# A graph network block on one core: node tiles and convolution moved into the steps of the edge-sorting loop

## The chip, the cores and the metric

The kernel runs on one core of one Trainium2 chip. The metric is the device time of one execution in microseconds. Before the change it is 5445.8 us, the median of 3 runs (5443.65 to 5456.67).

Engines are called PE (TensorE), DVE (VectorE), ACT (ScalarE), POOL (GpSimd) and SP (SyncE). Each works through its own instructions in program order and waits for the others by semaphores. SP issues the plain DMAs, POOL the indirect ones.

## The reference, cut to what matters

Three branches work on 6250 nodes with 256 features and 206250 edges: a message-passing layer over the edges, a mixer that works on every node row, and a mixture of experts at the end. The change touches these parts:

```
# edge branch, for each edge
h  = silu(edge_attr @ fc_w1 / sqrt(8)); h = silu(h @ fc_w2 / 8)
wA, wB, wC, wD = split(h @ fc_w3 / 8)            # "radial products", 4 x 64
es, ev = ys[dst], yv[dst]                        # ys = xs @ w1_s / 8, yv likewise, per node
mid = products of w, es, ev and edge_sh
ns  = segment_sum(mid, src); deg = segment_sum(1, src)
# mixer branch, for each node row (kernel positions of the convolutions off the centre fall on padding)
h = logmap0(proj(layernorm(x))) @ w_qkv[2]       # 256 -> 768 channels, the "convolution"
h = relu(batchnorm(h))                           # mean and variance over all nodes
t = h; s = pointwise(depthwise(t))
q, k, v per group of 32; norm over all 1536 channels; linear attention
fx = out @ w_res
```

## The kernel before, in words

A program of seven phases. Each is a block in which all engines start and at whose end all meet.

**phase_nodes.** The node ids of all edges (128 x 1616) are loaded and cut to bucket numbers (49 buckets of 128 nodes). Each bucket's count of edges "at or above" is one instruction over all of them: DVE does 25 (L318), ACT 23 (L404). DVE then takes the moments of 49 node tiles of 128 rows (L324). PE sums the counts over the partitions (L442), and a chain of small DVE instructions, each of which waits for the last ("tally", L327 to L352), makes the start of each bucket and the plan of the gather's windows. Then follow, tile by tile, normalizing on DVE (L394) and ACT (L419), transposes on PE (L453), copies (L386, L424), the projection (L462) and its copy (L430), and stores to y_d and sc_d. The transposed tiles stay in the on-chip memory hT (region_c).

**phase_convolve.** 13 chunks of 512 nodes, each with 6 output tiles of 128 channels: two matmuls (L513), a copy (L529), the batch statistics (L543), a store to conv_d. POOL clears the accumulator (L502).

**phase_sort.** 101 steps of 16 edge tiles of 128 edges, in two halves (h = 0, 1) of 8 tiles. A step has 8 places j. For each half:

- *hots*, DVE: node id cut into bucket and lane (L759, L760), one-hot of the bucket `hi` (L764) and of the lane `lo` (L769).
- *ranks*, PE: position of each edge in its bucket, by one matmul with a triangle (L1022) and one for each of the 8 tiles (L1024); *degrees* (L1033).
- *places*, DVE: rank plus base (L779, L781), times the one-hot (L784), reduced (L786), and the index written (L791), which waits until the scatters of the half's indices in the step before have landed.
- *first, second*: two products on PE (L999, L1004), each followed by a Silu on ACT (L894, L899).
- *stage*, PE (L1013): the radial products of two edge tiles, 2 logical matmuls (4 instructions) of 128 x 128 by 128 x 256 with zeros in half the weight rows. One stage for each place j, by turns into bank_w[0], which ACT drains, and bank_w[1], which DVE drains.
- *scaled*: rows of the sorted edge table out of the bank: ACT (L921, L922) on even j, DVE (L803, L806) on odd j. *meta*, ACT (L909 to L911): further columns of the rows.
- *scatter*, POOL (L733): one indirect DMA for each of the 16 tiles of a step. It waits for the indices and meta at slots 0 and 8, and for the rows' engine at each even slot.

One tile of the **mixer** goes beside two steps: it has 16 places, one for each j of the two steps. Place 0 and 1: transposes on PE (L1048), with ACT's copies (L943) at 1 and 2; 2 and 3: pointwise product (L1057), with copies at 3 and 4; squares on ACT (L933) at 3 and 5; keys and values on DVE (L815, L816) at 5, a sum (L857) at 6; the roots on ACT (L953, L954, with a table load) at 6; *factor* on DVE (L822 to L830) at 7; reciprocals on DVE (L863) at 8, 9, 10; ReLU of the next tile on ACT (L928) at 8 and 9; *attention* on DVE (L837, L838, L843) at 11; transposes on PE (L1063) at 12, ACT's copy (L959) at 13; residual product (L1069) and a square (L962) at 14; ACT's copy (L966) at 15. 49 tiles take the first 98 steps.

What sets the order is the text: each engine runs `step`, a list of these pieces by j, and after the pieces of the sort at a j come those of the mixer at that j:

```
for j in range(HALF):                            # PE
    if j == 1: mlp1(1, ..); ranks(1, ..); degrees(1, ..)
    if j == 2: mlp2(2 * i + 1)
    if j == 5: mlp1(0, ..); ranks(0, ..); degrees(0, ..)
    if j == 6: mlp2(2 * i + 2)
    stage(...)                                   # for place j + 1
    mixer(t, HALF * half + j)
```

SP loads each half's node ids, attributes and harmonics for the next step when the pieces that read them are done, loads the mixer's next tile and stores its last.

**phase_gather** (L1270, L1166 and others), combine, residual and experts follow; the change leaves them as they are.

Of the kernel before, what the change touches and what calls it, by code (L numbers as in the profile page):

```python
# [32 lines left out]
P = 128  # L33
N = 6250
# [191 lines left out]
def phase_nodes(nc, e):  # L226

    io, ar, st = e.io, e.arena, e.stat
    ar.reset()
    e.wq, e.bn_gb, e.wq_ld = ar.take(2, CH), ar.take(2, NCH), e.sem("wq_ld")  # L230
    wy = ar.take(2, D)
    above, bias = ar.take(NB), ar.take(NB)
    count, wins, first, jump = ar.take(NB + 1), ar.take(NB), ar.take(NB), ar.take(NB)
    step_no, plan = ar.take(TP), ar.take(3, TP)
    past = ar.take(TP, NB)
    ones = ar.take(P)
    xn = ar.take(G7, D)
    hin = ar.take(G7, D)
    xnT = ar.take(G7, 2, P)
    ysc = ar.take(G7, 2, D)  # L240
    pack = Arena(ysc.rearrange("p a b c -> p (a b c)"), 2 * G7 * D)
    every = pack.take(NTE).bitcast(I32)
    bucket = pack.take(NTE // 2).bitcast(BF16)
    flag = [every.bitcast(BF16)[:, n * NTE:(n + 1) * NTE] for n in range(2)]
    flag_a = [xnT.rearrange("p a b c -> p (a b c)")[:, n * NTE // 2:(n + 1) * NTE // 2].bitcast(BF16) for n in range(2)]
    bst = ar.take(NT, 6)
    mean, var = ar.take(NT), ar.take(NT)
    s1, s2, q, l1, l2, sq, ser, msk, e2 = (ar.take(NT) for _ in range(9))
    rstd, ascale, norm = st[:, 0], st[:, 1], st[:, 2]
    ident = e.ident  # L250
    PARTS = ((0, 16), (16, 32), (32, 44), (44, NT))
    x_v = io["x"].rearrange("(t p) d -> p t d", p=P)
    x_ld, w_ld = [e.sem(f"x_ld{g}") for g in range(len(PARTS))], e.sem("wy_ld")
    id0, id1 = e.sem("ident0"), e.sem("ident_ready")
    src_ld, bk, cnt_d, cnt_a, tot = (e.sem(n) for n in (
        "src_all_ld", "buckets", "counted_dve", "counted_act", "bucket_totals"))
    BY_ACT = range(1, 24)
    BY_DVE = range(24, NB)
    bs_done, v, a = e.sem("bn_done"), e.sem("nodes_vec"), e.sem("nodes_act")
    xn_rdy, hin_rdy, t_done, xnT_rdy, hT_rdy = (e.sem(n) for n in (  # L260
        "xn_ready", "hin_ready", "node_transposed", "xnT_ready", "hinT_ready"))
    y_done, ysc_rdy = e.sem("y_done"), e.sem("ysc_ready")
    st_y = e.stored
    bank_x = [(e.banks[0], e.banks[1], e.banks[6])[r] for r in ROT]
    bank_h = [(e.banks[4], e.banks[5], e.banks[7])[r] for r in ROT]
    bank_y = [e.banks[2 + k % 2] for k in range(G7)]
    Y_AGO = (1, 2, 2, 2, 2, 2, 2)

    with nc.Block() as block:
        @block.sync  # L270
        def _(sp):
            sp.dma_start(every, io["src"].rearrange("h p t -> (h p t)").rearrange("(q n) -> q n", q=P)
                         ).then_inc(src_ld, 16)
            sp.dma_start(wy, io["w_nodes"]).then_inc(w_ld, 16)
            for g, (lo, end) in enumerate(PARTS):
                sp.dma_start(e.acc[:, :].rearrange("p (t h d) -> p t h d", h=2, d=D)[:, lo:end, 1], x_v[:, lo:end, :]
                             ).then_inc(x_ld[g], 16)

            sp.dma_start(e.wq, io["w_qkv"][2].rearrange("(k p) c -> p k c", p=P)).then_inc(e.wq_ld, 16)
            for n, name in enumerate(("bn_g", "bn_b")):  # L280
                sp.dma_start(e.bn_gb[:, n], io[name]).then_inc(e.wq_ld, 16)
            sp.wait_ge(bk, 25)
            sp.dma_start(e.plan_d.rearrange("k (p c) -> p k c", p=P), plan).then_inc(w_ld, 16)

            def each(it):
                for k in range(G7):
                    sp.wait_ge(ysc_rdy, G7 * it + (k + 1))
                    sp.dma_start(e.y_d[bass.ds(it * (G7 * P) + k * P, P), :], ysc[:, k, 0]).then_inc(st_y[k], 16)
                    sp.dma_start(e.sc_d[bass.ds(it * (G7 * P) + k * P, P), :], ysc[:, k, 1]).then_inc(st_y[k], 16)
            steps(sp, NT // G7, each)  # L290
            for k in range(G7):
                sp.wait_ge(st_y[k], 32 * (NT // G7))
            sp.wait_ge(w_ld, 32)

        @block.gpsimd
        def _(pool):
            pool.memset(ident[:], 0.0).then_inc(id0, 1)
            pool.memset(ones, 1.0)
            pool.iota(bias.bitcast(I32), pattern=[[1, NB]], base=0, channel_multiplier=0)
            pool.iota(step_no.bitcast(I32), pattern=[[1, TP]], base=0, channel_multiplier=TP).then_inc(id0, 1)  # L300
            pool.wait_ge(id0, 2)
            pool.affine_select(out=ident[:], in_=ident[:], compare_op=ALU.not_equal, fill=1.0, base=0,
                               pattern=[[-1, P]], channel_multiplier=1).then_inc(id1, 1)

        @block.vector
        def _(dve):
            link = linker(dve, v)
            tally = linker(dve, bk)
            bstf = bst.rearrange("p a b -> p (a b)")
            dve.wait_ge(id1, 1)  # L310
            tally(dve.tensor_scalar(bias, bias.bitcast(I32), -1.0, 0.5, ALU.mult, ALU.add))
            tally(dve.tensor_copy(step_no, step_no.bitcast(I32)))
            dve.wait_ge(src_ld, 16)
            tally(dve.tensor_scalar(every, every, 7, None, ALU.logical_shift_right))
            tally(dve.tensor_copy(bucket, every))
            for n, b in enumerate(BY_DVE):
                free(dve, cnt_d, n - 1)
                dve.tensor_scalar(flag[n % 2], bucket, float(b), None, ALU.is_ge, ALU.add,  # L318
                                  accum_out=above[:, b:b + 1]).then_inc(cnt_d, 1)
            dve.memset(above[:, 0:1], float(NTE)).then_inc(cnt_d, 1)  # L320
            for g, (lo, end) in enumerate(PARTS):
                dve.wait_ge(x_ld[g], 16)
                with dve.Fori(lo, end) as i:
                    dve.bn_stats(col(bstf, 6 * i, 6), raw(e, i)).then_inc(bs_done, 1)  # L324

            dve.wait_ge(cnt_a, len(BY_ACT))
            tally(dve.tensor_scalar(above[:, 1:24], above[:, 1:24], 0.5, 0.5 * NTE, ALU.mult, ALU.add))  # L327
            tally(dve.memset(count[:, NB:NB + 1], 0.0))
            dve.wait_ge(tot, 1)
            tally(dve.tensor_copy(count[:, 0:NB], e.banks[0][:, 0:NB]))  # L330
            tally(dve.tensor_scalar(e.start[:], count[:, 0:NB], -1.0, float(EP), ALU.mult, ALU.add))
            tally(dve.tensor_tensor(wins, count[:, 0:NB], count[:, 1:NB + 1], ALU.subtract))
            tally(dve.tensor_scalar(wins.bitcast(I32), wins, float(WIN - 1), None, ALU.add))
            tally(dve.tensor_scalar(wins.bitcast(I32), wins.bitcast(I32), 9, None, ALU.logical_shift_right))
            tally(dve.tensor_copy(wins, wins.bitcast(I32)))
            tally(dve.tensor_tensor_scan(first, ones[:, 0:NB], wins, 0.0, ALU.mult, ALU.add))
            tally(dve.tensor_tensor(first, first, wins, ALU.subtract))
            tally(dve.scalar_tensor_tensor(out=jump, in0=first, scalar=-float(WIN), in1=e.start[:], op0=ALU.mult,
                                           op1=ALU.add))
            tally(dve.tensor_copy(wins, jump))  # L340
            tally(dve.tensor_tensor(jump[:, 1:NB], jump[:, 1:NB], wins[:, 0:NB - 1], ALU.subtract))
            tally(dve.tensor_tensor(past, step_no.rearrange("p (c o) -> p c o", o=1).broadcast_to([P, TP, NB]),
                                    first.rearrange("p (o b) -> p o b", o=1).broadcast_to([P, TP, NB]), ALU.is_ge))
            tally(dve.tensor_reduce(plan[:, 1], past, AX.X, ALU.add))
            tally(dve.tensor_tensor(past, past, jump.rearrange("p (o b) -> p o b", o=1).broadcast_to([P, TP, NB]),
                                    ALU.mult))
            tally(dve.tensor_reduce(plan[:, 0], past, AX.X, ALU.add))
            tally(dve.scalar_tensor_tensor(out=plan[:, 0], in0=step_no, scalar=float(WIN), in1=plan[:, 0],
# [120 lines left out]
def phase_convolve(nc, e):  # L469
# [15 lines left out]
    with nc.Block() as block:  # L485
        @block.sync
        def _(sp):
# [5 lines left out]
            def each(n):  # L493
                store(n, 512)
# [1423 lines left out]
```

## Time and profile before

| | |
|---|---|
| median of 3 runs | 5445.8 us |
| profiled execution | 5442.99 us |
| its span, first to last instruction | 5441.2 us |
| busy: PE | 4483.3 us (82%) |
| DVE | 3691.7 us (68%) |
| ACT | 3096.7 us (57%) |
| POOL | 3487.5 us (64%) |
| granted clock of PE, mean | 0.940 |

Busy time is what the profiler records as instructions at work; register, branch, semaphore and DMA-issuing instructions do not count, except that POOL's indirect DMAs show as its work. In the lines of groups, "idle before" is the engine's idle time just ahead of the group's instructions, followed by what ended most of it; "issue" means that nothing in the profile was waited for. In timelines, successive instructions of an engine overlap by their pipeline tails: from start to start is an instruction's slot, its own duration is longer by the tail.

### The profile page before, as it was taken

How to read it: one execution, taken by the hardware profiler on the slowest of the kernel's cores; microseconds unless marked ns; L12 is line 12 of the kernel's file. 1: busy time of each engine (PE TensorE's matmuls, PEld its weight loads, DVE VectorE, ACT ScalarE, POOL GpSimd, SP SyncE). 2: the span in 40 equal slices, each digit the busy share in tenths (PEclk: the TensorE clock that was granted, in tenths of full speed). 3: DMA queues.
4: the chain of work that ended last, by engine and by line, in shares of the span. 5: the costliest groups of instructions: out<-in, count | busy, mean ns of one | idle time of the engine just before them, and what ended most of it. 6: DMA issues, size and time to landing. Idle time of an engine off the chain costs nothing. (4 is left out here: it accounts for less than half of the span.)

```text
span 5441.2 us, 92176 instructions
## 1 busy us (share of the span) xinstructions
PE 4483.3 (82%) x17470; PEld 2645.8 (49%) x17471; DVE 3691.7 (68%) x7446; ACT 3096.7 (57%) x10108; POOL 3487.5 (64%) x3590
## 2 busy tenths in 40 slices
PE   3978888888888888858888888888888888873898
PEld 2456666666666666633333333333333333343666
DVE  7356666676676676647877787778777877647223
ACT  5445555555555555536666666666666666555322
POOL 0147777777777777767777777777777777723400
PEclk9999999999999999979999999999999999986799
DMA  3333333333333333336666666666666666771000
GB/s 112 143 130 124 125 122 122 126 122 124 126 122 124 124 123 123 123 131 199 208 195 209 204 211 196 196 201 210 201 205 195 205 201 203 178 147 55 20 23 24
DMA packets 442937, 806.49 MB, mean 148 GB/s; under 512 B 160388, under 2 KB 264452, under 8 KB 442886
## 3 DMA queue, kind: packets, MB, share of 16 engines
q0 software_dynamic: 164352, 453.97, 26.1%
q1 hardware_dynamic: 278534, 351.92, 21.2%
q8 instruction: 21, 0.34, 0.0%
q14 instruction: 30, 0.25, 0.0%
HBM read 543.29 MB, written 262.28 MB: 148 GB/s over the span
## 5 line engine op out<-in xcount | busy, mean ns | idle before, releaser
L1166 POOL DMA_INDIRECT region_c<-y_d,scratch x1808 | 1782.9, 986 | 625.1 <-issue 472.5
L1270 PE MATMUL bank<-region_c,scratch 128*128 128x512 f32 x3616 | 1724.2, 622 | 351.6 <-DVE region_c L1230 280.3
L733 POOL DMA_INDIRECT sorted_d<-scratch x1616 | 1571.3, 972 | 507.7 <-issue 464.1
L1270 PEld LDWEIGHTS bank<-region_c,scratch 128*128 128x128 f32 x3616 | 681.3, 196 | 1374.1 <-issue 1166.0
L1013 PE MATMUL bank<-scratch 128*128 128x256 f32 x3232 | 912.1, 408 | 325.1 <-DVE scratch L806 256.2
L1246 ACT ACTIVATE bank<-region_c,scratch 128x64 f32<-128x64 f32 x3616 | 1036.0, 303 | 248.5 <-DMA region_c<-y_d,scratch 242.6
L1013 PEld LDWEIGHTS bank<-scratch 128*128 128x128 f32 x3232 | 592.6, 197 | 574.4 <-DVE scratch L806 318.5
L1192 DVE TENSOR_TENSOR region_c<-region_c,scratch 128x512 f32<-128x512 f32 x452 | 312.7, 692 | 557.2 <-DMA region_c<-y_d,scratch 557.2
L1254 ACT ACTIVATE acc<-bank 128x512 f32 x452 | 269.8, 597 | 612.2 <-PE bank L1272 611.8
L1246 ACT ACTIVATE scratch<-region_c,scratch 128x64 f32<-128x64 f32 x1808 | 604.0, 334 | 0.0
L1272 PE MATMUL bank<-acc,ident 128*128 x904 | 461.9, 593 | 0.0
L1209 DVE TENSOR_TENSOR region_c<-region_c,scratch 128x768 f32<-128x768 f32 x452 | 432.7, 957 | 0.0
L1199 DVE TENSOR_TENSOR region_c<-region_c,scratch 128x768 f32<-128x768 f32 x452 | 429.8, 951 | 0.0
L791 DVE TENSOR_SCALAR scratch<-scratch 128x8 uint32<-128x8 f32 x202 | 35.4, 175 | 480.2 <-DMA sorted_d<-scratch 479.9
L1182 DVE SCALAR_TENSOR_TENSOR scratch<-bank,scratch 128x512 f32<-128x512 f32 x452 | 335.6, 743 | 7.9 <-DMA scratch<-sorted_d 7.9
L894 ACT ACTIVATE scratch<-bank 128x512 f32<-128x512 f32 x202 | 120.6, 597 | 331.4 <-PE bank L999 326.3
L899 ACT ACTIVATE scratch<-bank 128x512 f32<-128x512 f32 x201 | 120.0, 597 | 318.8 <-PE bank L1004 317.6
L1272 PEld LDWEIGHTS bank<-acc,ident 128*128 128x128 f32 x904 | 172.3, 191 | 218.8 <-issue 218.8
L921 ACT ACTIVATE scratch<-bank,scratch 128x128 f32<-128x128 f32 x808 | 248.7, 361 | 31.5 <-PE bank L1013 30.9
L999 PE MATMUL bank<-scratch 128*128 128x128 f32 x1616 | 256.5, 312 | 11.2 <-DMA scratch<-in_w_fc_dram 11.2
L999 PEld LDWEIGHTS bank<-scratch 128*128 128x128 f32 x1616 | 250.1, 228 | 21.5 <-DMA scratch<-in_w_fc_dram 11.4
L769 DVE TENSOR_TENSOR scratch<-bank,scratch 128x1024 bf16<-128x1024 f32 x202 | 245.2, 1214 | 0.0
(292 smaller groups left out, 6311.3 us busy)
## 6 DMA issues: line engine op xcount, KB each, us to landing
scratch<-sorted_d SPq DMA_DIRECT2D x452, 524.0 KB, 3.8
region_c<-y_d,scratch POOLq DMA_INDIRECT x1808, 3.2
sorted_d<-scratch POOLq DMA_INDIRECT x1616, 2.6
region_c<-conv_d SPq DMA_DIRECT2D x49, 384.0 KB
conv_d<-scratch SPq DMA_DIRECT2D x72, 256.0 KB, 2.0
scratch<-in_a_dram SPq DMA_DIRECT2D x101, 64.0 KB
y_d<-scratch SPq DMA_DIRECT2D x49, 128.0 KB, 1.7
sc_d<-scratch SPq DMA_DIRECT2D x49, 128.0 KB, 1.8
```

What stands on the lines that cost most here:

```text
L733: pool.indirect_dma_start(e.sorted_d, bass.IndirectOffsetOnAxis(ap=idx[:, slot:slot + 1], axis=0), rows[:, slot], None).then_inc(put[slot] ...
L999: mm = pe.matmul(bank_h[:, q * P:(q + 1) * P], w1v[:, 4 * h + q], a8, start=True, stop=True)
L1013: mm = pe.matmul(bank_w[s][:, k * D:(k + 1) * D], h2T[h][:, q * P:(q + 1) * P], w3z[:, k], start=True, stop=True)
L1166: pool.indirect_dma_start(y[k][:, t], None, e.y_d, bass.IndirectOffsetOnAxis(ap=pay[k][:, t, DST:DST + 1].bitcast(U32), axis=0)).then_inc( ...
L1182: dve.scalar_tensor_tensor(out=hot[k], in0=lane_p.rearrange("p (o n) -> p o n", o=1).broadcast_to([P, TP, P]), scalar=col(lows, s), in1=pa ...
L1192: dve.tensor_tensor(blocks(k)[:, :, 0::7], y[k][:, :, 0:MUL].rearrange("p t (o u) -> p t o u", o=1).broadcast_to([P, TP, 2, MUL]), pay[k][ ...
L1199: dve.tensor_tensor(blocks(k)[:, :, 4:7], y[k][:, :, MUL:D].rearrange("p t (c u) -> p t c u", c=3), pay[k][:, :, 3 * MUL:D].rearrange("p t ...
L1209: dve.tensor_tensor(blocks(k)[:, :, 1:4], blocks(k)[:, :, 7:8].broadcast_to([P, TP, 3, MUL]), pay[k][:, :, SH + 1:SH + 4].rearrange("p t ( ...
L1246: last = act.activation(out, y[k][:, t, MUL * (c + 1):MUL * (c + 2)], ACT.Copy, scale=pay[k][:, t, SH + 1 + c:SH + 2 + c])
L1254: act.activation(col(e.acc, b * (2 * D), 2 * D), banks[k][:, :], ACT.Copy).then_inc(flushed, 1)
L1270: pe.matmul(banks[k][:, :], hot[k][:, t], msg[k][:, t], start=(t == 0), stop=False)
L1272: pe.matmul(banks[k][:, :], ident[:], col(e.acc, b * (2 * D), 2 * D), start=False, stop=True).then_inc(summed, 1)
```

## The change

phase_nodes and phase_convolve are gone as phases; the program begins with phase_sort. It starts with the loads, then the counts (ACT 26 buckets, DVE 22), the totals, and the first half's pieces. The rest of the tallies follows on DVE after the first `places`. Then the 101 steps, each with something beside it:

- steps 0 to 5: moments of the node tiles (steps 1 to 3, two at each j) and the small chains on them (4 and 5);
- 14 steps: node tiles, 7 for each two steps;
- 26 steps: convolution, one chunk of 6 tiles for each two steps;
- 1 step: batch statistics, loads for the mixer;
- 49 steps: one mixer tile in **one** step, places 2j and 2j + 1 at each j. The ReLU moves to places 10 and 11;
- 5 steps: the accumulator cleared by DVE.

The node tiles' buffers lie in the accumulator, and banks 5 to 7 serve nodes, convolution and mixer in turn.

```diff
+SA, SN, SC = 6, 2 * (NT // G7), 2 * (N // 512 + 1)
+CONV_AT = (0, 3, 5, 8, 11, 13)
+def sort_steps(eng, step, early, node, conv, norm, mix, rest):
+    for i in range(SA):
+        step(i, lambda j: early(i, j))
+    def nodes(it):
+        for q in range(2):
+            step(2 * it + (SA + q), lambda j: node(it, HALF * q + j))
...
+    def chunk(n, w):
+        for q in range(2):
+            step(2 * n + (CONV0 + q), lambda j: conv(n, w, HALF * q + j))
...
+    step(NORM0, norm)
+    def mixed(t, ahead):
+        def extra(j):
+            mix(t, 2 * j, ahead)
+            mix(t, 2 * j + 1, ahead)
+        step(t + MIX0, extra)
...
+    for i in range(REST0, NI):
+        step(i, lambda j: rest(i - REST0, j))
```

The radial products: a stage now covers four edge tiles and writes both banks, with matmuls of 64 rows; its matmuls alternate between the upper and the lower 64 rows. It waits for ACT and for DVE:

```diff
-                free(pe, (w_act, w_dve)[s], i4 + j // 2)
-                for k in range(2):
-                    mm = pe.matmul(bank_w[s][:, k * D:(k + 1) * D], h2T[h][:, q * P:(q + 1) * P], w3z[:, k],
-                                   start=True, stop=True)
-                mm.then_inc(w_done, 1)
+                free(pe, w_act, n)
+                free(pe, w_dve, n)
+                for t in range(2):
+                    at = (2 * q + t) * P
+                    for k in range(2):
+                        own = slice(MUL * k, MUL * (k + 1))
+                        last = pe.matmul(bank_w[k][:, t * D:(t + 1) * D], h2T[h][own, at:at + P], w3z[own, k],
+                                         start=True, stop=True)
+                        if t == 1:
+                            last.then_inc(w_done, 1)
```

Its places on PE are j = 1, 3, 5, 7 (for the next pair), and both ACT and DVE run scaled at each even j:

```diff
-                    if j < 7 or not last:
-                        nj = (j + 1) % HALF
-                        stage(4 * i if j < 7 else 4 * i + 4, nj // 4, nj, 2 * i + (j + 1) // 4)
-                    if t is not None:
-                        mixer(t, HALF * half + j)
+                    if j % 2 == 1 and (j < 7 or not last):
+                        stage(4 * i + (j + 1) // 2, (j + 1) // 2 % 4, 2 * i + (j + 1) // 4)
+                    extra(j)
...
-                    if j % 2 == 1:
-                        scaled(8 * i + j, j // 4, i, j)
-                    if t is not None:
-                        mixer(t, HALF * half + j)
+                    if j % 2 == 0:
+                        scaled(i, j // 2)
+                    extra(j)
```

Ranks: DVE adds the one-hots in pairs and in fours after hots (four small sums a step), and PE needs four matmuls besides the triangle in place of eight:

```diff
-                for t in range(HALF):
-                    mm = pe.matmul(bank_p[:, (t + 1) * NB:(HALF + 1) * NB].rearrange("p (t b) -> p t b", b=NB), allone,
...
+                pe.matmul(tiles.rearrange("p (t b) -> p t b", b=NB)[:, 1::2], allone, hi[h][:, 0:HALF:2],
+                          start=False, stop=False, skip_group_check=True)
...
+                dve.tensor_tensor(pairs[h], hi[h][:, 0:HALF:2], hi[h][:, 1:HALF:2], ALU.add).then_inc(hot, 1)
+                dve.wait_ge(hot, 4 * H + 3)
+                dve.tensor_tensor(quads[h], pairs[h][:, 0::2], pairs[h][:, 1::2], ALU.add).then_inc(hot, 1)
```

POOL's scatters keep their number; slots 0, 4, 8, 12 wait for ACT's rows and slots 1, 5, 9, 13 for DVE's:

```diff
-                if slot % 2 == 0:
-                    pool.wait_ge((w_act, w_dve)[slot // 2 % 2], 4 * i + (slot // 4 + 1))
+                if slot % 4 < 2:
+                    pool.wait_ge((w_act, w_dve)[slot % 2], 4 * i + (slot // 4 + 1))
```

On SP, the stores of node tiles and convolution come at j = 3 and 7 of a step, behind the loads of the half before and ahead of those of the next; the mixer's store and load come after the loads of the first half.

## Rows read from the trace of the kernel before

**Rows 1.** The windows of four stretches: us, each engine's busy time, PE clock, DMA.

```profile
51.30:333.80 282.50, 212.57 (x758) 121.16 (x759) 133.05 (x312) 116.43 (x248) 20.92 (x6) 0.97 0.35 124
333.80:2397.40 2063.60, 1703.62 (x10107) 1316.94 (x10104) 1408.55 (x3298) 1130.67 (x3286) 1571.32 (x1616) 0.93 0.38 123
1000.00:1040.85 40.85, 34.28 (x202) 26.33 (x202) 28.26 (x66) 22.57 (x67) 31.09 (x33) 0.92 0.37 125
2335.00:2375.00 40.00, 30.98 (x168) 23.47 (x169) 21.06 (x52) 11.89 (x42) 30.25 (x33) 0.87 0.33 112
```

**Rows 2.** The page's group of the scatters.

```profile
L733 POOL DMA_INDIRECT sorted_d<-scratch x1616 | 1571.3, 972 | 507.7 <-issue 464.1
```

**Rows 3.** Timeline up to the first scatter: start, us, engine, line, operation.

```profile
7.35 1.64 ACT L404 ACTIVATE scratch<-scratch 128x1616 bf16<-128x1616 bf16 x1 [5.34 <-DVE scratch L315]
...
43.12 1.62 ACT L404 ACTIVATE scratch<-scratch 128x1616 bf16<-128x1616 bf16 x1
...
77.38 0.63 PE L442 MATMUL bank<-scratch 128*128 128x49 f32 x2 [77.38 <-DVE scratch L328]
...
80.75 0.36 DVE L342 TENSOR_TENSOR scratch<-scratch 128x196 f32<-128x196 f32 x1
...
82.93 0.17 DVE L352 TENSOR_SCALAR scratch<-scratch 128x4 int32<-128x4 f32 x1
...
333.84 1.18 POOL L733 DMA_INDIRECT sorted_d<-scratch  x1 [15.48 <-issue]
```

**Rows 4.** DVE's timeline in a mixer tile.

```profile
1002.39 0.16 DVE L822 TENSOR_SCALAR region_c<-region_c 128x2 f32<-128x2 f32 x1
...
1011.27 0.17 DVE L791 TENSOR_SCALAR scratch<-scratch 128x8 uint32<-128x8 f32 x1 [0.71 <-DMA sorted_d<-scratch]
...
1014.69 0.16 DVE L759 TENSOR_SCALAR scratch<-scratch 128x8 int32<-128x8 int32 x1
```

**Rows 5.** ACT's timeline in a mixer tile.

```profile
1022.14 0.38 ACT L966 ACTIVATE region_c<-bank 128x256 f32<-128x256 f32 x1 [0.60 <-PE bank L1069]
...
1023.68 0.38 ACT L922 ACTIVATE scratch<-bank 128x256 f32<-128x256 f32 x1
...
1029.11 0.62 ACT L921 ACTIVATE scratch<-bank,scratch 128x128 f32<-128x128 f32 x2
...
1029.87 1.09 ACT L943 ACTIVATE region_c<-bank 128x256 f32<-128x256 f32 x2
...
1034.86 0.60 ACT L894 ACTIVATE scratch<-bank 128x512 f32<-128x512 f32 x1 [1.70 <-PE bank L999]
...
1035.35 0.84 ACT L933 ACTIVATE region_c<-region_c 128x768 bf16<-128x768 f32 x1
...
1039.33 1.28 ACT L953 ACT_TABLE_LOAD   x1
...
1040.82 0.19 ACT L954 ACTIVATE region_c<-region_c 128x1 f32<-128x1 f32 x1
```

**Rows 6.** PE's timeline in a mixer tile.

```profile
1020.13 1.89 PE L1069 MATMUL bank<-region_c 128*128 128x256 f32 x8
...
1024.31 1.06 PE L999 MATMUL bank<-scratch 128*128 128x128 f32 x8
...
1025.39 0.95 PE L1024 MATMUL bank<-scratch 128*128 128x392 bf16 x8
...
1026.39 1.11 PE L1013 MATMUL bank<-scratch 128*128 128x256 f32 x4
...
1027.34 0.38 PE L1048 MATMUL bank<-ident,region_c 128*128 128x128 f32 x2
...
1029.28 1.05 PE L1057 MATMUL bank<-region_c 128*128 128x128 f32 x8
```

**Rows 7.** PE's timeline right behind two idle times.

```profile
1002.52 2.08 PE L1013 MATMUL bank<-scratch 128*128 128x256 f32 x4 [2.98 <-DVE scratch L806]
...
2380.01 4.37 PE L1013 MATMUL bank<-scratch 128*128 128x256 f32 x12 [2.15 <-DVE scratch L806]
```

More of the change, by code:

```diff
@@ new lines, in mix, with rest @@
+            def mix(t, p, ahead):
+                if p == 0 and (not isinstance(t, int) or t):
+                    store_mix(t - 1)
+                if p == 4 and ahead:
+                    sp.wait_ge(m_done, 4 * t + 4)
+                    load_mix(t + 1)
+            def rest(n, j):
+                if n == 0 and j == 0:
+                    store_mix(NT - 1)
+            sort_steps(sp, step, nothing, node, conv, norm, mix, rest)
+            for k in range(G7):
+                sp.wait_ge(st_y[k], 32 * (NT // G7))
@@ L886, in _ @@
+            sort_steps(dve, step, early, node, conv, norm, mix, rest)
             dve.wait_ge(deg_done, NH)
@@ L981, in step @@
                     if j % 2 == 0:
-                        scaled(8 * i + j, j // 4, i, j)
-                    if t is not None:
-                        mixer(t, HALF * half + j, ahead)
+                        scaled(i, j // 2)
+                    extra(j)
+            act.wait_ge(bk, 4)
+            for n, b in enumerate(BY_ACT):
+                free(act, cnt_a, n - 1)
+                act.activation(flag_a[n % 2], bucket, ACT.Sign, bias=bias[:, b:b + 1], accum_out=above[:, b:b + 1]
+                               ).then_inc(cnt_a, 1)
             first(0)
@@ L988, in _ @@
             act.activation(h2T[0], bank_h[:, :], ACT.Silu, scale=0.125).then_inc(silu2, 1)
-            relu(0, 0)
-            relu(0, 1)
-            edge_steps(act, step)
+            act.wait_ge(cnt_d, len(BY_DVE))
+            act.wait_ge(cnt_a, len(BY_ACT))
+            sort_steps(act, step, early, node, conv, norm, mix, nothing)
         @block.tensor
@@ new lines, in conv @@
+            def conv(n, w, p):
+                if p in CONV_AT:
+                    c = CONV_AT.index(p)
+                    if isinstance(n, int) and n == 0 and c == 0:
+                        pe.wait_ge(wq_ld, 48)
+                        pe.wait_ge(hT_rdy, NT)
+                    free(pe, conv_out, NCH * n + (c - 1))
+                    for k in range(2):
+                        mm = pe.matmul(e.banks[6 + c % 2][:, 0:w], wq[:, k, c * P:(c + 1) * P],
+                                       hT[:, k, bass.ds(n * 512, w)], start=(k == 0), stop=(k == 1))
+                    mm.then_inc(conv_done, 1)
@@ L1039, in mixer, with mix @@
+            def mix(t, place, ahead):
                 if place in (0, 1):
@@ L1077, in step @@
                         ranks(1, 2 * i + 1)
[L1078 removed]
+                        degrees(1)
                     if j == 2:
@@ L1095, in _ @@
             mlp1(0, 0, 0)
+            pe.wait_ge(cnt_d, len(BY_DVE) + 1)
+            pe.wait_ge(bk, 6)
+            pe.matmul(e.banks[6][:, 0:NB], ones, above, start=True, stop=True).then_inc(tot, 1)
             ranks(0, 0)
-            degrees(0, 0)
+            degrees(0)
             mlp2(0)
-            stage(0, 0, 0, 0)
-            edge_steps(pe, step)
+            stage(0, 0, 0)
+            sort_steps(pe, step, nothing, node, conv, nothing, mix, nothing)
 def phase_gather(nc, e):
```

805 lines of the change are left out of this document (397 added, 408 removed).

## The prediction

> **What bounds the kernel now.** I read the windows first. Node tiles and convolution hold 51.3 to 333.8 us, with PE busy 212.6 us and POOL 20.9. The sorting loop holds 333.8 to 2397.4, that is 2063.6 us or 20.43 us for each of its 101 steps [rows 1]. In it every engine but POOL has gaps. The page's group for the scatters shows why POOL sets the pace: 1616 scatters of 0.972 us, and 507.7 us of idle time ahead of them, 0.31 each, nearly all put down to "issue", that is, to nothing it waits for. So 16 x 1.28 = 20.4 us is one step [rows 2]. The loop is bound by POOL's own instruction rate, and whatever else runs in it is free as long as a step of all the others stays under 20.43 us. That is what the change draws on, and what it has to be tested by.
>
> The timelines of DVE, ACT and PE then give the pieces of a step, and how they hand over to each other.
>
> **What is removed: the time ahead of the first scatter.** ACT counts 23 buckets from 7.35 us, one each 1.626 us (43.12 less 7.35, over 22) [rows 3]. With 26 it ends at 49.6; DVE's share falls by three, so it is not later. Then: the totals' matmul and the tallies after it, which took 77.38 to 83.10 = 5.7 us [rows 3]; the first ranks, places, second MLP product and radial product, partly beside them, and the first hots(1) and scaled rows of DVE, which now stand behind the tallies and gate the second scatter (w_dve). I put DVE's row at 49.7 + 5.7 + 2.0 (places) + 2.4 (hots) + 0.7 (scaled) = 60.5 us, so the loop starts as if at 60. Before, the first scatter is at 333.84 [rows 3]. Gain **274 us**; the unknown is 5 us either way. After the loop nothing changes: the gather starts from the last scatter as before.
>
> **What is added to the steps.** Node tiles and convolution go into 40 steps. Their busy time, over 40, is 3.3 us of DVE, 2.9 of ACT and 5.3 of PE [rows 1]. Plain steps have DVE 10.5, ACT 5.9 and PE 15.5 us of 20 [rows 1], so by busy time POOL covers them: DVE about 15, ACT 9, PE 21 less what the row tiles and the shorter ranks take away (below). The stores to y_d, sc_d and conv_d stand in SP's queue ahead of the next half's src, dst and sh loads, which have half a step of slack. The node tiles' hand-overs (DVE to ACT to PE to DVE, one tile each two places) cost between nothing and 3 us a step; I take 1 us for 14 steps, nothing for 26 convolution steps, 6 us for the one step of the norm, in which SP waits for the last conv_d store before it loads for the mixer. **+20 us.** If POOL's cover were gone, all of the 116 to 213 us of an engine would come back [rows 1].
>
> The radial products: 4 edge tiles per stage as pairs of 64-row matmuls, 8 instructions where each stage of 4 had served 2 tiles. No row shows 64-row matmuls. One end: pairs run beside each other, 8 in the slot of 4, 0.95 us (1026.39 to 1027.34) [rows 6]; the other: one after another, 1.9 us. I take 0.95, since the two halves use different rows and banks. PE then loses 3.8 us of work a step, which gains nothing under POOL. But one stage now fills both banks, and waits for ACT and DVE both; before, one bank was filled while the other was drained.
>
> **The mixer, one tile in one step instead of two.** This decides. By busy time it fits: a mixer tile costs DVE 28.26 - 21.06 = 7.2 us [rows 1], on 10.5, with the new sums of one-hots (a 196-wide one took 0.36 us [rows 3], the 98-wide one less; 4 of them, 1.2 us): 18.9 us of 20.43. But the engines take their orders in one sequence, and places 0 to 15 of the mixer are a chain over three engines that must now end within a step. I follow it from T0, the end of DVE's last scaled rows of a step (j = 6).
>
> PE may only start the next step's first stage at T0 (it waits for w_dve), and the residual product stands behind it: 0.06 + 0.95 + 1.89 (1020.13) [rows 6] = T0 + 2.9.
> ACT copies it, then meta and scaled(0): 1022.14 to 1024.06 = 1.92 us [rows 5]; begun at 3.0 the copy ends at 3.4, and scaled at 4.9.
> PE from 3.4: narrow transposes 0.2 (0.38 with their tail) [rows 6], then MLP product, ranks, degrees and stage(1), which took 1024.31 to 1027.34 = 3.03 [rows 6]; I take off 0.43, as 4 rank matmuls stand in place of 8, whose row has 0.95 with its tail: 2.6; the first pointwise product 1.05 (1029.28) [rows 6]. Its end is T0 + 7.3.
> ACT from 7.4, in its order: copy 0.49, square 0.84, Silu 0.49, scaled(1) 0.76, copy 0.4, square 0.84 and the read of its sum (0.1, an estimate), table load and two roots 1.68 [rows 5], 5.6, and 0.1 for hand-overs: the norm is there at **T0 + 13.1**.
> DVE then has factor, hots, three reciprocals, attention, places and two scaled ahead of the next T0. Exactly these stand between 1002.39 and 1014.69 [rows 4]: 12.30 less a wait of 0.71 for a scatter = 11.6, plus 0.6 for the new sums of one hots and 0.1 for hand-overs: 12.3 [rows 4].
> The round is 13.1 + 12.3 = **25.4 us**, 5.0 over POOL's. POOL does not tighten it: its scatters 13 to 15 wait for the same T0, and have landed by T0 + 6.
>
> PE's clock comes on top. The last work of PE ahead of T0 is the four attention transposes, 2 us before, and 3 us of idle time lie ahead of those. After 2.15 us of idle time 12 matmuls of 256 columns took 4.37 us instead of 3.0 (+1.4); after 2.98 us four took 2.08 instead of 1.11 (1026.39 in [rows 6]), about twice the time: the lower of the clock's two levels, 1.2 for 2.4 GHz [rows 7]. The mean granted clock is 0.92 with a mixer tile in two steps and 0.87 in plain ones [rows 1]: it falls as PE's gaps grow. At that level through stage and residual product it is +2.7. Ends +1.4 and +2.7; I take 2.0, as the idle time is near the first row and the work ahead of it as thin as at the second. Round **27.4 us**: 49 x (27.4 - 20.43) = **+342 us**.
>
> The Trainium skill ("TensorEngine Tiling (Array Packing)", Key Properties) says that changing the tiling mode drains TensorE. Each stage changes it twice. No run here shows its size; with a drain as long as the tail of a matmul group (1.11 less 0.95), four of them on the chain would add some 0.6 us to the round, and 31 us to the sum.
>
> **Sum**: 5441.2 - 274 + 342 + 20 = 5529 us of span, and 1.8 us around it: 5531. The profiled execution (5443.0) stands 2.8 us under the median of the runs (5445.8), so no correction is worth making.
>
> **Rivals.** (A) Faster: the queues run ahead of each other more than my chain allows, and POOL stays the bound. For it: the busy sums above, DVE 18.9 of 20.43; and DVE's wait for a scatter ahead of the index write [rows 4], which is pure slack. Against: T0 to T0 is in program order with waits at every joint. A round of 20.4 to 23 us gives 5190 to 5315. Chance 0.12.
> (B) The chain is as drawn, but the clock stays up or the hand-overs are shorter: 25.4 gives 5433; 23 to 26 us give 5315 to 5462. The gain of 274 less 20 is spent at 254/49 = 5.2 us a step, that is, a round of **25.6 us** decides between faster and slower. Chance 0.20, a little more than half of it on the faster side.
> (C) My forecast, 26 to 29 us: 5462 to 5610. Chance 0.45.
> (D) The pairs of 64-row matmuls do not overlap: +1.9 us on the slow stage, +0.95 on stage(1), round 30.2: 49 x 9.8 = 480, and the node steps go to 2 or 3 us over: 5690. Or a drain or a longer slow clock does the same. Chance 0.23.
> That the change does not do what it says (work dropped, or left ahead of the loop) I see no sign of in the diff.
>
> **Numbers.** Predicted 5531 us. Range 5370 to 5690: it leaves out A (0.12), the fast end of B and the slow end of D. A difference under 0.3% (16 us) can't be told from none in this kernel. Faster: A and just over half of B, less the band, 0.22. Same 0.07. Slower 0.71.
>
> **What will show it.** First scatter at 57 to 61 us. In the early, plain and convolution steps 20.4 us a step and POOL's idle time before a scatter 0.30; in the 49 mixer steps 27 us, with POOL waiting for DVE's and ACT's rows at scatters 9 and 13, DVE waiting for ACT's copies (keys_values) and its roots (factor), PE idle some 5 us for hots, and a granted clock well under 0.92. DVE's wait for scatters at the index write [rows 4] vanishes there. The radial stage of 8 matmuls takes 1 us at the full clock if pairs overlap, 1.9 if not. The forecast is wrong if the mixer steps stay near 20.4 us (then some wait in my chain was not one), or if node or convolution steps are over 22 us.

## The result and the profile after

The changed kernel takes 5557.5 us (median of 4 runs, 5551.5 to 5565.7), the kernel before 5446.0 beside it: ratio **1.020**, 95% interval 1.018 to 1.022. It is slower by 111 us, although its first scatter comes 276 us sooner. Its profiled span is 5549.4 us.

The page first: TensorE's clock over the 40 slices, then groups of instructions (count, busy us, mean ns, idle time before and what ended it).

```profile
PEclk9899999888887788887999999999999999996799
...
L531 POOL DMA_INDIRECT sorted_d<-scratch x1616 | 1580.5, 978 | 938.2 <-issue 463.3
...
L1005 PE MATMUL bank<-scratch 64*128 64x256 f32 x3232 | 560.7, 473 | 426.5 <-DVE scratch L622 300.4
...
L595 DVE TENSOR_TENSOR scratch<-bank,scratch 128x392 f32<-128x392 f32 x202 | 113.4, 561 | 274.7 <-PE bank L1023 271.4
L1016 PE MATMUL bank<-scratch 128*128 128x441 bf16 x202 | 84.3, 417 | 249.3 <-DVE scratch L587 249.1
```

The scatters are as long as before, but POOL now idles 938 us ahead of them instead of 508 [rows 2]. Where, the windows tell: the mixer steps, the steps ahead of them, and the last ones (us, then each engine's busy time, granted clock, DMA share).

```profile
1025.00:2419.30 1394.30, 933.64 (x5284) 636.25 (x5285) 941.00 (x2158) 791.52 (x2148) 775.90 (x784) 0.81 0.30 98
...
82.00:1025.00 943.00, 731.38 (x4302) 468.88 (x4300) 634.09 (x1643) 406.08 (x1256) 711.05 (x738) 0.91 0.43 146
2419.30:2521.00 101.70, 57.35 (x334) 37.20 (x332) 69.39 (x168) 30.00 (x101) 77.68 (x79) 0.80 0.33 109
```

The 49 mixer steps take 1394.3 us, **28.46 us each**; those ahead of them 20.5. No engine is busy for much over two thirds of a mixer step. The waits in that window name each other in a ring (us in total, times, longest):

```profile
ACT region_c L950 <- PE bank L1106: 301.6, 49, 7.0
POOL sorted_d L531 <- ACT scratch L857: 299.8, 98, 4.7
PE bank L1016 <- DVE scratch L587: 236.8, 49, 5.1
...
DVE scratch L595 <- PE bank L1023: 228.3, 49, 5.4
...
ACT scratch L833 <- PE bank L992: 196.6, 49, 6.5
...
PE bank L1005 <- DVE scratch L622: 111.8, 49, 2.4
DVE region_c L716 <- ACT region_c L927: 108.8, 49, 2.3
```

One round of the ring, from the timeline. It begins where DVE's last scaled rows end, at 1414.76, which is the prediction's T0 (start us, us, engine, line, operation, idle time before it and what ended that).

```profile
1414.34 0.42 DVE L622 COPY scratch<-bank 128x256 f32<-128x256 f32 x1
...
1414.90 1.14 PE L1005 MATMUL bank<-scratch 64*128 64x256 f32 x8 [2.30 <-DVE scratch L622]
...
1415.96 3.67 PE L1106 MATMUL bank<-region_c 128*128 128x256 f32 x8
...
1419.75 0.38 ACT L950 ACTIVATE region_c<-bank 128x256 f32<-128x256 f32 x1 [5.91 <-PE bank L1106]
...
1421.48 0.38 ACT L857 ACTIVATE scratch<-bank 128x256 f32<-128x256 f32 x1
...
1430.10 0.17 DVE L723 TENSOR_SCALAR region_c<-region_c 128x2 f32<-128x2 f32 x1 [1.05 <-ACT region_c L938]
...
1434.22 0.55 PE L1016 MATMUL bank<-scratch 128*128 128x441 bf16 x1 [4.82 <-DVE scratch L587]
...
1435.61 2.08 PE L1005 MATMUL bank<-scratch 64*128 64x256 f32 x8
1437.62 2.08 PE L992 MATMUL bank<-scratch 128*128 128x512 f32 x2
...
1442.44 0.42 DVE L622 COPY scratch<-bank 128x256 f32<-128x256 f32 x1
1443.00 1.85 PE L1005 MATMUL bank<-scratch 64*128 64x256 f32 x8 [2.31 <-DVE scratch L622]
```

PE's stage of radial products cannot start before T0, the residual product (L1106) stands behind it in PE's queue, ScalarE's copy (L950) waits 5.9 us for that, and ScalarE's rows, squares and roots follow one after another until DVE may compute its factor at T0 + 15.3. Then DVE works 12.8 us to the next T0, while PE idles 4.8 us for the one-hots and the clock drops: the same stage of 8 takes 1.14 us at 1414.90 and 2.08 at 1435.61.

**Where the time went.** First scatter 333.84 [rows 3] to 57.78: -276.1. From first to last scatter 2062.6 us (to 2396.44) before and 2463.3 (to 2521.07) now: +400.7, of which 49 x 8.03 = 393 in the mixer steps. Behind the last scatter 3044.8 and 3028.3: -16.5, in work that the change doesn't touch. That stretch took 3015 to 3046 us in the kernels below, so I take this for spread. Sum +108, as the spans say.

### The profile page after: what moved, and what is told of

It is laid out like the page before. It is cut to its first block and busy times, and to the rows that moved or that the text cites. A ratio compares the mean times of both kernels' runs of the same rounds, so it can differ in the third digit from the quotient of the medians.

```text
span 5549.4 us, 90836 instructions
## 1 busy us (share of the span) xinstructions
PE 4301.2 (78%) x16662; PEld 2356.9 (42%) x16663; DVE 3816.9 (69%) x7885; ACT 3092.3 (56%) x10117; POOL 3466.9 (62%) x3589
## 5 line engine op out<-in xcount | busy, mean ns | idle before, releaser
L1308 PE MATMUL bank<-region_c,scratch 128*128 128x512 f32 x3616 | 1706.0, 616 | 348.0 <-DVE region_c L1268 236.4
L1005 PE MATMUL bank<-scratch 64*128 64x256 f32 x3232 | 560.7, 473 | 426.5 <-DVE scratch L622 300.4
L1005 PEld LDWEIGHTS bank<-scratch 64*128 64x128 f32 x3232 | 343.6, 222 | 597.8 <-issue 295.7
L833 ACT ACTIVATE scratch<-bank 128x512 f32<-128x512 f32 x201 | 119.6, 595 | 443.7 <-PE bank L992 443.7
L595 DVE TENSOR_TENSOR scratch<-bank,scratch 128x392 f32<-128x392 f32 x202 | 113.4, 561 | 274.7 <-PE bank L1023 271.4
L1016 PE MATMUL bank<-scratch 128*128 128x441 bf16 x202 | 84.3, 417 | 249.3 <-DVE scratch L587 249.1
L987 PEld LDWEIGHTS bank<-scratch 128*128 128x128 f32 x1616 | 224.8, 211 | 69.3 <-issue 59.6
L987 PE MATMUL bank<-scratch 128*128 128x128 f32 x1616 | 245.2, 300 | 9.2 <-DMA scratch<-in_w_fc_dram 9.2
L992 PE MATMUL bank<-scratch 128*128 128x512 f32 x404 | 246.7, 696 | 0.0
```

The costliest lines, as they stand in the source:

```text
L987: mm = pe.matmul(bank_h[:, q * P:(q + 1) * P], w1v[:, 4 * h + q], a8, start=True, stop=True)
L1005: last = pe.matmul(bank_w[k][:, t * D:(t + 1) * D], h2T[h][own, at:at + P], w3z[own, k], start=True, stop=True)
L1308: pe.matmul(banks[k][:, :], hot[k][:, t], msg[k][:, t], start=(t == 0), stop=False)
```

## The experiments

A step's time is the distance between the starts of every sixteenth scatter, as a mean over the steps that hold the mixer; the clock is the granted one of a stretch of these steps. The ratio is to the kernel before, run beside each.

| kernel | mixer step, us | clock | median, us | ratio, 95% interval |
|---|---|---|---|---|
| after | 28.46 | 0.81 | 5557.5 | 1.0202, 1.0183 to 1.0220 |
| e1 two tiles in flight | 22.25 | 0.89 | 5249.8 | 0.9651, 0.9623 to 0.9679 |
| e2 residual later | 26.84 | 0.79 | 5480.4 | 1.0087, 1.0059 to 1.0115 |
| e3 whole rows | 29.00 | 0.87 | 5606.5 | 1.0317, 1.0289 to 1.0345 |
| e4 products added | 26.41 | 1.00 | 5456.1 | 1.0040, 1.0024 to 1.0055 |
| e5 before, one step | 23.92 | 0.99 | 5578.8 | 1.0280, 1.0234 to 1.0326 |
| e6 e3 and e4 | 27.55 | 1.00 | 5498.7 | 1.0146, 1.0102 to 1.0191 |
| e7 e1 and e3 | 22.89 | 0.95 | 5292.4 | 0.9754, 0.9713 to 0.9794 |
| e8 e1 and e4 | 23.80 | 0.99 | 5326.8 | 0.9824, 0.9783 to 0.9866 |
| e10 own banks | 23.89 | 0.97 | 5329.6 | 0.9824, 0.9793 to 0.9854 |
| e11 e1 and e10 | 21.54 | 0.95 | 5209.6 | 0.9607, 0.9582 to 0.9633 |
| e12 e5, shared wait | 27.27 | 0.92 | 5754.3 | 1.0606, 1.0579 to 1.0633 |
| e13 e11, plain ranks | 20.65 | 0.98 | 5171.8 | 0.9552, 0.9509 to 0.9595 |

My theory after reading the profile was the chain as the prediction drew it: the mixer's 16 places within one step. The first four runs test it from four sides.

**Two tiles in flight.**

```diff
         def extra(j):
-            mix(t, 2 * j, ahead)
-            mix(t, 2 * j + 1, ahead)
+            if old:
+                mix(t - 1, HALF + j, new)
+            if new:
+                mix(t, j, ahead)
```

> The kernel after, with the mixer tile spread over two steps again and two tiles in flight: step i issues places j of tile t and places 8+j of tile t-1, so the number of steps with mixer work grows from 49 to 50 and no engine's work changes. Theory (the 28.46 us round is a chain: DVE's last write, PE's stage and residual product, ScalarE's copies, PE's pointwise product, ScalarE's norm, DVE's tail; each engine waits for the others in it): with a step between first and second half the chain is cut, the round falls to 20.4 to 22 us, and the time is 5557 - 49 x (28.46 - 20.5..22) = 5165 to 5260, about 5200. Rival (the three engines' own busy time at the low TensorE clock bounds the round): round 26 or more, time 5440 or more.

5249.8 us, 22.25 us a step: a gain of 6.2 us a step, and the fastest of these four. With the same work, DVE's busy share of a mixer step rises from 67% (941.0 of 1394.3 us) to 85% (896.6 of 1050), as its windows show:

```profile
1068.00:2118.00 1050.00, 776.60 (x5081) 580.71 (x5080) 896.62 (x2070) 749.66 (x2064) 726.85 (x753) 0.89 0.39 124
```

The chain was the bound, not busy time. Which of its links made it so long, this run does not tell.

**The residual product and its copy a step later.**

```diff
-                if place == 14:
-                    pe.wait_ge(aT, t + 1)
+                if place == 6 and (not isinstance(t, int) or t):
+                    residual(t - 1)
```

> The kernel after, with the residual product of a mixer tile (four matmuls) and ScalarE's copy of it issued in the middle of the next step, in a bank of their own, so that they no longer stand between DVE's last write of a round and ScalarE's copy of the per-edge scalars. Theory (both lie on the round's chain: 2.0 us of residual product and about 1 us of copy): round 25.5 to 26.5 us, time 5557 - 49 x 2..3 = 5410 to 5475, about 5440. Rival (the round is bound elsewhere, by PE's or DVE's busy time): less than 0.5 us a round, 5535 or more.

26.84 us a step, 5480.4 us: 1.6 us less, on the theory's side but short of its 2 to 3. The two are on the chain. That it is not their full length goes with the clock, which fell on to 0.79: in the round at 1393.97 the stage behind T0 takes 2.08 us, where the kernel after had 1.14 at 1414.90. How much of the rest is the clock and how much another wait, this run does not separate.

**Whole rows instead of half-row pairs.**

```diff
-                        own = slice(MUL * k, MUL * (k + 1))
+                        own = slice(0, P)
```

> The kernel after, with each radial product taken over all 128 rows again (the other half meets the zero half of the weights), 8 row-tiled matmuls a stage of pairs becoming 8 full ones. Theory (a stage of 8 takes 1.06 us as half-row pairs and 1.9 at full clock as whole rows; two to three stages lie on the mixer round's chain): round +1.6 to 2.8 us, time 5640 to 5720, about 5680; the steps ahead of the mixer stay at 20.46. Rival (half rows buy nothing in time, or the PE stages lie beside other work): 5557, within 10 us.

29.00 us, 5606.5: only 0.5 us a step, between the two. Most steps here take either 27.6 or 30.6 us, at granted clocks of 0.88 and 0.83 (windows of one step each), and over all mixer steps the clock is 0.87 instead of 0.81. The longer products hold up the clock that they are paid in.

**TensorE kept at work.**

```diff
+            def warm(n):
+                for _ in range(n):
+                    pe.matmul(e.banks[5][:, 0:D], wbd[:, 0], wres[:, 0], start=True, stop=True)
...
+                if place == 8:
+                    warm(8)
```

> The kernel after, with 16 matmuls added to each mixer round whose result nobody reads (fp32, 128x256, 8 ahead of the hots and 4 on either side of the transposes), placed in TensorE's idle stretches. Theory (the granted clock of 0.81 costs the round some 2 us against full clock): the granted clock of these steps rises to 0.9 or more and the round falls by 1 to 2 us in spite of the added work: 5430 to 5500, about 5460. Rival (the clock does not matter, or the added products delay the ones that count): 5557 or more.

The windows view of its mixer steps:

```profile
1025.00:2320.00 1295.00, 1068.89 (x6871) 816.08 (x6871) 941.68 (x2160) 795.51 (x2150) 787.90 (x785) 1.00 0.32 105
```

Full clock throughout, 26.41 us a step, 5456.1: 2.05 us less, net of whatever the added products delay, where the prediction had 2.0 for the clock. DVE and ScalarE are busy as long as in the kernel after, the time between is shorter. Where it went, the same place of a round shows (T0 is 1416.38 here):

```profile
1417.59 1.99 PE L1114 MATMUL bank<-region_c 128*128 128x256 f32 x8
...
1430.05 0.17 DVE L723 TENSOR_SCALAR region_c<-region_c 128x2 f32<-128x2 f32 x1 [1.04 <-ACT region_c L938]
```

The residual product takes 1.99 us instead of 3.67, and DVE's factor begins at T0 + 13.7 instead of 15.3.

**One step per tile, alone.** The kernel before, the mixer's 16 places in one step and the last 52 steps plain.

```diff
                     if t is not None:
-                        mixer(t, HALF * half + j)
+                        mixer(t, 2 * j)
+                        mixer(t, 2 * j + 1)
```

> The kernel before with one thing of the change alone: the mixer tile in one step of 16 scatters instead of two. Whole-row products, the order of the stages and the start at 333 us stay. Theory (one step per mixer tile makes each such step a chain across DVE, PE and ScalarE that is longer than POOL's 20.4 us of scatters): the 49 mixer steps take 28 to 30 us as with whole rows in the kernel after, time 5434 + 49 x (28..30 - 20.43) = 5805 to 5905, about 5850. Rival (the long round comes from other parts of the change, such as the order of the places or the row tiles): 5434, within 30 us.

5578.8 us, 23.92 us a step: neither. This is the miss that matters. One step per tile costs 3.5 us a step, not 8, and the clock stays at 0.99. The other 4.5 us come from something else in the change, and the theory that all of it is the mixer's chain falls.

**Whole rows at full clock** (e3's and e4's edits together).

> The kernel after with whole-row radial products and the 16 added matmuls a round that hold the clock up. Whole rows alone made the mixer step 29.0 us instead of 28.46 at a granted clock of 0.87 instead of 0.81, and the added matmuls alone 26.41 at 1.00. Theory (the whole rows lengthen the chain by 0.8 us per stage that lies on it, one to three stages, and this was hidden by the clock that the longer products kept up): step 27.2 to 28.8 us, time 5456 + 49 x 0.8..2.4 = 5495 to 5575, about 5530. Rival (only 0.5 us of the products' time lies on the chain whatever the clock): step 26.9, 5480 or less.

27.55 us, 5498.7: within the theory's range at its lower half. At equal clock the half rows are worth 27.55 - 26.41 = 1.14 us a step. So with whole rows and a clock as high as e5's the changed kernel still takes 3.6 us more than e5.

**Two tiles in flight: whole rows, added products** (e1 with e3's edit, and with e4's).

> Two tiles in flight and whole-row radial products. In the version with two tiles DVE is busy some 20 of 22.25 us of a mixer step. Theory (what bounds that round is DVE's own work with short waits of 0.7 to 0.9 us on ScalarE, so PE's 4 x 0.85 us more a half step matters little): step 22.3 to 23.0, time 5250 to 5290. Rival (PE's stages lie on the round's path there as well): step 23.5 or more, 5310 or more.

22.89 us a step as expected; the 5292.4 us are 2 above the range of times.

> Two tiles in flight and the 16 added matmuls a round. Theory (DVE's own work bounds the round of 22.25 us; the clock of 0.89 enters only through the waits that are left, some 2.4 us a round): the clock rises to about 1.00 and the step falls by 0 to 0.7 us, 5215 to 5250. Rival (the clock still costs the round as it did with one tile, 2.05 us of 28.46): step 20.5 or less, 5165 or less; or the added products delay PE, now busy 16 of 22 us: over 5265.

The rival: 23.80 us, slower, though the clock is 0.99. Its windows view, then its waits:

```profile
1069.00:2119.00 1050.00, 949.88 (x6160) 740.59 (x6157) 849.03 (x1935) 707.22 (x1936) 687.23 (x704) 0.99 0.36 117
```

```profile
ACT scratch L832 <- PE bank L995: 188.6, 44, 4.7
POOL sorted_d L535 <- ACT scratch L861: 107.8, 89, 3.1
```

TensorE is busy 90% of it, and ScalarE waits up to 4.7 us for the first MLP product, which stands behind added ones in TensorE's queue. In e1 TensorE was busy 74% of the time (776.60 of 1050 us) where the kernel after had 67%, so there is less idle time for added products to fill.

**The other suspect: the stage that fills both banks.** A stage of row tiles writes ScalarE's bank and DVE's, so it waits for both to have been read. The next run gives each engine its own stages of two whole-row products again, as in the kernel before, and leaves all else of the change.

```diff
-                free(pe, w_act, n)
-                free(pe, w_dve, n)
-                for t in range(2):
-                    at = (2 * q + t) * P
-                    for k in range(2):
...
+                free(pe, (w_act, w_dve)[s], i4 + j // 2)
+                for k in range(2):
+                    mm = pe.matmul(bank_w[s][:, k * D:(k + 1) * D], h2T[h][:, q * P:(q + 1) * P], w3z[:, k],
```

> The kernel after with the radial products in the form of the kernel before: eight stages a step of two whole-row products, the even ones for ScalarE's bank and the odd ones for DVE's, each waiting only for the engine that reads its bank, and DVE scaling at the odd places; everything else of the change stays. With whole rows and this order in the kernel before, one step per mixer tile took 23.8 us at a granted clock of 0.99, against 27.6 at full clock in the kernel after with whole rows. New theory (the row tiles write both banks in one stage, so each of the four stages waits for both readers, DVE and ScalarE walk in lock-step, and that, not the one step per tile alone, makes the round 28.5): step 24.0 to 25.5 us, the clock back to 0.95 or more by itself, time 5557 - 49 x 3.0..4.5 = 5335 to 5410, about 5350. Rival (the pairs and quads of the ranks, some 1 us a round on DVE, or other parts of the change, make the difference): step 27 or more, 5485 or more.

23.89 us a step, 5329.6 us: 98 us faster than the kernel before (ratio 0.982) where the whole change is 111 slower. The clock is back at 0.97 with nothing added. The timeline around the same place of a round:

```profile
1708.74 1.03 PE L1000 MATMUL bank<-scratch 128*128 128x256 f32 x4
...
1709.66 1.99 PE L1100 MATMUL bank<-region_c 128*128 128x256 f32 x8
...
1710.65 0.42 DVE L622 COPY scratch<-bank 128x256 f32<-128x256 f32 x1
...
1711.49 1.03 PE L1000 MATMUL bank<-scratch 128*128 128x256 f32 x4
...
1711.77 0.39 ACT L949 ACTIVATE region_c<-bank 128x256 f32<-128x256 f32 x1 [1.63 <-PE bank L1100]
```

T0 is 1711.07 here. The stage for ScalarE's bank (1708.74) and the residual product (1709.66) run ahead of it, and only the stage for DVE's bank comes behind it. ScalarE's copy starts at T0 + 0.7, in the kernel after at T0 + 5.0.

This edit takes more away than the shared wait: with it go the half rows, the four double stages and DVE's rows at even places. The converse isolates the wait, with no product, byte or instruction of another kind: the one-step version of the kernel before, in which each stage for ScalarE's bank waits for DVE too (the stage for DVE's bank behind it then finds its own wait met).

```diff
-                free(pe, (w_act, w_dve)[s], i4 + j // 2)
+                if s == 0:
+                    free(pe, w_act, i4 + j // 2)
+                    free(pe, w_dve, i4 + j // 2)
```

> The kernel before with one step per mixer tile, and nothing more than this: each stage for ScalarE's bank waits for DVE's bank to be read too, as the stage of the row tiles must. No product, no byte and no instruction of DVE or ScalarE is added. Theory (the shared wait makes the round): 23.9 us becomes 26.0 to 28.0, time 5579 + 49 x 2..4 = 5680 to 5780. Rival (the wait is met anyway, and other parts of the change make the difference): 24.5 or less, under 5610.

27.27 us a step instead of 23.92, 5754.3 us, as the theory has it; the clock falls from 0.99 to 0.92. Its waits:

```profile
PE bank L1016 <- DVE scratch L805: 290.0, 122, 2.7
POOL sorted_d L732 <- ACT scratch L922: 251.2, 123, 4.1
ACT region_c L966 <- PE bank L1072: 202.0, 41, 5.7
```

The wait moves along the same ring: PE for DVE's last copy, ScalarE up to 5.7 us for the residual product, POOL for ScalarE's rows. And it stands where the chain has it. With each round of the traces cut at T0 and at the start of DVE's factor, DVE's part, from the factor to T0, is a mean of 12.2 us both in e5 and in e12; the part from T0 to the factor grows from 11.8 to 15.1. The kernels that hold the whole change or most of it have 12.8 us (after, e4) and 12.6 (e10) for DVE's part, and from T0 to the factor 15.7 after, 13.7 in e4 and 11.3 in e10.

**Both cures.**

> Two tiles in flight, and the radial products in the form of the kernel before (own banks, own waits). Theory (two causes of waiting, the mixer's chain within one step and the stage that needs both readers; with both taken away POOL's 20.4 us or DVE's 20 us of work bound the step): step 20.4 to 21.6 us, time 5250 - 49 x 0.7..1.8 = 5160 to 5215, the fastest of all. Rival (with two tiles in flight the shared stage is hidden): step 22.2 or more, 5250 or more.

21.54 us, 5209.6: in the range. Then the last part of the change on it, the pairs and quads of the ranks, undone.

```diff
-                dve.tensor_tensor(pairs[h], hi[h][:, 0:HALF:2], hi[h][:, 1:HALF:2], ALU.add).then_inc(hot, 1)
-                dve.wait_ge(hot, 4 * H + 3)
-                dve.tensor_tensor(quads[h], pairs[h][:, 0::2], pairs[h][:, 1::2], ALU.add).then_inc(hot, 1)
```

> The kernel with two tiles in flight and own banks, with the ranks as in the kernel before: nine products a half step, 441 columns and then 392 down to 49, instead of five, and no pairs and quads on DVE. By the rows DVE loses 0.47 us a half step and PE gains 2.6 - 1.5 = 1.1 us a half step, 2.3 a step, on top of the 17.9 of 21.5 us that it is busy. Theory (in that version PE's queue is as full as DVE's, so what PE gains counts for more than what DVE loses): step 22.0 to 23.5 us, 5210 + 49 x 0.5..2.0 = 5235 to 5310. Rival (DVE's work sets the step): step 20.6 to 21.2, 5160 to 5195.

The rival again: 20.65 us a step and 5171.8 us, faster, and the fastest of all. Windows of the two, first with pairs and quads, then without:

```profile
1060.00:2060.00 1000.00, 834.67 (x5001) 670.08 (x5002) 875.85 (x2034) 742.48 (x2032) 738.19 (x742) 0.95 0.40 129
```

```profile
1060.00:2040.00 980.00, 860.66 (x5477) 684.17 (x5476) 846.17 (x1893) 754.40 (x2068) 745.81 (x759) 0.98 0.41 134
```

DVE was the busiest in both, 88% and 86%, and TensorE's busy share rises from 83 to 88% only. My 2.3 us of added TensorE work did not come: 834.67/1000 x 21.54 = 18.0 us a step against 860.66/980 x 20.65 = 18.1. The rank products are more and the clock that all of them run at is higher, 0.98 for 0.95. That the ranks also start earlier, without waiting for two sums of DVE, may be a part of it; these runs do not separate the two.

## Why the prediction was right, and where it was not

Slower, and within the range: forecast 5531, measured 5557. Its steps, one by one:

- **The early start**: forecast 274 us; measured 276.1, less 4.8 for a first step of 25.2 us, in which the second scatter waits 3.67 us for DVE's rows: 271. Right, and for the reason given.
- **Node and convolution steps**: forecast +20 us; the 47 steps ahead of the mixer took 967 us against 47 x 20.43 = 960, and the 4.8 of the first step are most of that. POOL covered them: some 2.5 us in all, and the term was over by 18.
- **The order of the chain**: all joints that it drew are in the waits of the profile, in that order, and the factor on DVE begins at T0 + 15.3 where 13.1 + 2.0 were forecast.
- **The round**: 28.46 instead of 27.4 us, 52 us in all. DVE's part took 12.8 for 12.3. The clock was sized at 2.0 us and e4 gave 2.05 back, so it was the round at full clock that was short: 26.4 us for 25.4, by 0.6 from T0 to the factor (13.7 for 13.1 in e4) and by 0.5 in DVE's part.
- **Half-row pairs overlap**: a stage of 8 has a slot of 1.06 us (1414.90 to 1415.96) where 0.95 was taken and 1.9 was the other end; 8 whole-row ones take 1.81 in e6 (1519.40 to 1521.21). Rival D falls.
- **Sum**: +52 for the round, -18 for the node steps, +3 for the start and -17 behind the loop make the 20 that lie between 5531 and the profiled 5551. That the total came nearer than the round is luck: two errors the other way covered two thirds of its 52 us.

**The step that failed is the price of the row tiles.** The prediction saw that one stage now fills both banks and waits for ScalarE and DVE both, yet it wrote the row tiles down as 3.8 us of TensorE work saved "which gains nothing under POOL", and put the whole round on the mixer's one step. Its break-even of 25.6 us was held against that step alone. The runs share the 8.03 us out otherwise:

| from | to | us a step | x 49 |
|---|---|---|---|
| POOL's step, 20.43 | one step per tile, own banks (e10), 23.89 | +3.46 | +170 |
| e10 | stage shared, whole rows, full clock (e6), 27.55 | +3.66 | +179 |
| e6 | half-row pairs, full clock (e4), 26.41 | -1.14 | -56 |
| e4 | after, 28.46 | +2.05 | +100 |

The second line has e4's added products in it, and the order of stages and places as well as the wait. e5 to e12 gives 3.35 us for the shared wait alone, a fall of the clock from 0.99 to 0.92 included. Without added products, e10 to e3 (stage shared, whole rows) is 5.11 us and the clock falls from 0.97 to 0.87; the half rows then give 0.54 back, at a clock of 0.81. So a good part of the last line belongs to the shared stage too. How much of the 5.11 beyond the 3.35 is the order and how much the clock, these runs do not separate. From the kernel after to e10 it is 0.038 of 5428, 206 us, by the ratios, and 229 us at the last scatter (2521.07 and 2291.80). Without the row tiles and their shared stage the change is a gain of 98 us (e10). The chain that I followed contained the culprit in its first line, "PE may only start the next step's first stage at T0", and I never asked what the same chain would be if that line were not there.

The forecast cites the Trainium skill's "TensorEngine Tiling (Array Packing)", Key Properties, on the drain at a change of mode, with 0.6 us a round as an estimate from rows. The slot is 1.06 us where the old stage's was 0.95 [rows 6], which leaves at most some 0.11 us for the change back. For the change into half rows, the slot of the degrees' products just ahead of a stage is 0.30 us (1421.87 to 1422.17) against 0.21 before (1026.18 to 1026.39), some 0.09 more. The four changes that the estimate counted come to 0.4 us at most. The rule that counted stands on the same page of the Trainium skill, Restrictions and Gotchas, "Gotcha 1: PSUM Pressure": different row tiles write to different banks, may not access the same one together, and the software has to synchronize. That is why a stage here writes two banks, and in this kernel they have two readers: the shared wait is what that comes to, 3.35 us on a step of 23.92 (e12).

## What to carry to other kernels

Before you merge two stages of a producer, list who frees each buffer that the merged stage writes: one that waits for two readers runs at the pace of the later one, with all that stands behind it in the producer's queue. When a chain comes out too long, take each part of the change out of it in turn on paper; "this part only saves work" is a claim about busy time, and says nothing of waits. And a chain over several in-order queues can be cut by letting two tiles overlap: a second tile in flight took 6 us off a step of 28 here, more than any other single edit.

## What the hardware showed

- Matmuls on 64 rows, in pairs on the two halves of the array and into two banks, run side by side: 8 of 256 columns in a slot of 1.06 us at the full clock, against 1.81 for 8 whole-row ones (e6).
- TensorE's granted clock was 0.81 in steps of 28.5 us where TensorE idled in stretches of up to 5 us, and 1.00 in the same steps with 16 products more; 2.05 us a step came back. With two tiles in flight, where TensorE was busy 74% at a granted clock of 0.89 (e1), the same 16 products cost 1.55 us a step (e8).
- Whole rows raised the clock from 0.81 to 0.87, and so hid half of their own price: 0.54 us a step without and 1.14 with the clock held.
